# Outer products moved from VectorE to ScalarE in a selective-scan mixer, and the rectifier of a sweep moved the same way

### Which function is being tuned?

```python
dt = softplus(x_dbl[..., :dt_rank] @ W_dt.T + b_dt)
Bs, Cs = ...
A = -jnp.exp(A_log)
def step(h, inp):                       # over the 4096 tokens
    dt_t, B_t, C_t, u_t = inp
    dA = jnp.exp(dt_t[..., None] * A)
    h = dA * h + (dt_t * u_t)[..., None] * B_t[:, None, :]
    return (h, jnp.einsum('bdn,bn->bd', h, C_t))
...
def step(carry, s):                     # sweep: down, up, right, left over the image
    new = s + relu(conv1d(carry, w, b)) # 128 x 128 channels, 9 taps
    return (new, new)
```

### Which lines change?

ScalarE makes all 16 products of a block (`ON_ACT`), spread over the first six of each eight groups (`ACT_STEPS`), and VectorE none. There are six decay buffers for four, and ScalarE works four decays ahead for three. The softplus keeps its intermediate values in PSUM (`front`) and no longer in `soft_abs`; `out_proj`, `end_skip` and `make_dtu` move in the order of the groups. VectorE's initial credit on `scanned` is 8 for 4, which makes the counts in the waits larger without changing what `make_inject` and `keep` wait for. In the sweep ScalarE makes relu(conv + b) into `part` and VectorE only adds; before, VectorE added b to the whole slices once a pass and took max(conv, -b) plus that.

```diff
-ON_ACT = (2, 5, 7, 10, 12, 15)
+ON_ACT = tuple(PARTS * t + part for part in range(PARTS) for t in range(TB))
+ACT_STEPS = ((0, 1, 2), (3, 4, 5), (6, 7, 8), (9, 10, 11), (12, 13), (14, 15), (), ())
+DECAYS = 6
+LEAD = 4
...
-        decay = s.sb("decay", [C, 4, NT])
+        decay = s.sb("decay", [C, DECAYS, NT])
...
             def out_proj(U, V):
                 pe.wait_ge(gated, U + 1)
-                pe.wait_ge(front_step, STEPS * V + 8)
+                pe.wait_ge(corrected, V + 1)
...
-                        if n == 13:
+                        if n == 17:
                             out_proj(U, V)
...
-                    nc.scalar.activation(soft_abs[:, half], front[:, half], ACT.Abs, bias=bias).then_inc(front_step, 1)
                     nc.scalar.activation(soft_pos[:, half], front[:, half], ACT.Relu, bias=bias).then_inc(front_step, 1)
+                    act.wait_ge(front_step, STEPS * V + 7 + 2 * half)
+                    nc.scalar.activation(front[:, half], front[:, half], ACT.Abs, bias=bias).then_inc(front_step, 1)
...
-                nc.scalar.activation(soft_abs[:], soft_abs[:], ACT.Exp, scale=-1.0).then_inc(front_step, 1)
+                nc.scalar.activation(front[:], front[:], ACT.Exp, scale=-1.0).then_inc(front_step, 1)
...
-                nc.scalar.activation(dtu[:], soft_abs[:], ACT.Identity, bias=1.0).then_inc(front_step, 1)
+                nc.scalar.activation(dtu[:], front[:], ACT.Identity, bias=1.0).then_inc(front_step, 1)
...
-                act.wait_ge(scanned, GROUPS * U + (n + 1))
-                nc.scalar.activation(decay[:, n % 4], dt_rep[:, k], ACT.Exp,
+                act.wait_ge(scanned, GROUPS * U + ((7, 8, 3, 4, 5, 6)[n] if n < DECAYS else n + 3))
+                nc.scalar.activation(decay[:, n % DECAYS], dt_rep[:, k], ACT.Exp,
                                      scale=neg_a[:, n:n + 1]).then_inc(decayed, 1)
...
-                        if n < GROUPS - 3:
-                            make_decay(U, n + 3)
+                        if n < GROUPS - LEAD:
+                            make_decay(U, n + LEAD)
                         else:
-                            make_decay(V, n + 3 - GROUPS)
-                        if n % 8 < ACT_PRODS:
+                            make_decay(V, n + LEAD - GROUPS)
+                        for a in ACT_STEPS[n % 8]:
                             if n < 24:
-                                make_prod(U, q, n // 8 + 1, ON_ACT[n % 8])
+                                make_prod(U, q, n // 8 + 1, ON_ACT[a])
                             else:
-                                make_prod(V, vq, 0, ON_ACT[n % 8])
+                                make_prod(V, vq, 0, ON_ACT[a])
...
                         scan(U, n, q % 2)
-                        for a in (2 * (n % 8), 2 * (n % 8) + 1):
-                            if a >= DVE_PRODS:
-                                continue
-                            if n < 24:
-                                make_prod(U, q, n // 8 + 1, on_dve[a], first=(a == 0))
-                            else:
-                                make_prod(V, vq, 0, on_dve[a], first=(a == 0))
...
-                        if n == 16:
+                        if n == 20:
                             end_skip(i, U, q)
-                        if n == 20:
+                        if n == 19:
                             make_dtu(V, vq)
...
-                swept = slices(axis, slice(1, last))
-                nc.vector.tensor_scalar(swept, swept, w["sweep_b"][:, k:k + 1], None, ALU.add).then_inc(biased, 1)
...
-                        nc.vector.scalar_tensor_tensor(
-                            out=run[:, 1 - slot, g * G:(g + 1) * G, EDGE:EDGE + SIDE],
-                            in0=bank[:, g, 0:G * SIDE].rearrange("c (b l) -> c b l", b=G), scalar=neg_b[:, k:k + 1],
-                            in1=line(axis, at, g), op0=ALU.max, op1=ALU.add).then_inc(ready, 1)
+                        nc.vector.tensor_tensor(run[:, 1 - slot, g * G:(g + 1) * G, EDGE:EDGE + SIDE],
+                                                part[:, g].rearrange("c (b l) -> c b l", b=G),
+                                                line(axis, at, g), ALU.add).then_inc(ready, 1)
...
+                        act.wait_ge(convolved, done[k] + 2 * t + g + 1)
+                        nc.scalar.activation(part[:, g], bank[:, g, 0:G * SIDE], ACT.Relu,
+                                             bias=w["sweep_b"][:, k:k + 1]).then_inc(rectified, 1)
                         act.wait_ge(ready, made[k] + 2 * t + g + 3)
```

More of the change, by code:

```diff
@@ L270, in mamba_stage @@
         x_dbl = s.sb("x_dbl", [C, NT])
-        soft_abs = s.sb("soft_abs", [C, 2, NT])
         soft_pos = s.sb("soft_pos", [C, 2, NT])
         dt_rep = s.sb("dt_rep", [C, BLOCKS_OF_32, NT])
-        decay = s.sb("decay", [C, 4, NT])
+        decay = s.sb("decay", [C, DECAYS, NT])
         dtu_t = s.sb("dtu_t", [C, TB, INNER])
@@ L302, in mamba_stage @@
         dt_loaded = [s.sem(f"dt_loaded{k}") for k in range(BLOCKS_OF_32)]
-        prod_dve = s.sem("prod_dve")
         prod_act = s.sem("prod_act")
@@ L323, in mamba_stage @@
         STEPS = 13
-        DVE_PRODS = TB * PARTS - len(ON_ACT)
         ACT_PRODS = len(ON_ACT)
@@ L413, in make_inject @@
                 if k == 0:
-                    pe.wait_ge(prod_dve, DVE_PRODS * (QUADS * U + j + 1))
                     pe.wait_ge(prod_act, ACT_PRODS * (QUADS * U + j + 1))
-                pe.wait_ge(scanned, GROUPS * U + ((3, 4, 2)[n] if n < 3 else n + 2))
+                pe.wait_ge(scanned, GROUPS * U + ((7, 8, 6)[n] if n < 3 else n + 6))
                 for t in range(TB):
@@ L570, in copy_dtu @@
                 if half == 0 and not first:
-                    act.wait_ge(prod_dve, DVE_PRODS * QUADS * V)
                     act.wait_ge(prod_act, ACT_PRODS * QUADS * V)
@@ L611, in _ @@
             act.wait_ge(prepared, 1)
-            for n in range(3):
+            for n in range(LEAD):
                 make_decay(0, n)
@@ L670, in correct @@
                     dve.wait_ge(dt_stored, 16 * V)
-                nc.vector.scalar_tensor_tensor(out=dt[:], in0=dtu[:], scalar=-1.0, in1=soft_abs[:], op0=ALU.add,
+                nc.vector.scalar_tensor_tensor(out=dt[:], in0=dtu[:], scalar=-1.0, in1=front[:], op0=ALU.add,
                                                op1=ALU.subtract).then_inc(corrected, 1)
@@ L676, in make_dtu @@
                 nc.vector.tensor_tensor(dtu[:], dt[:], u[:, q % 2], ALU.mult).then_inc(dtu_ready, 1)
[L678 to L686, removed]
             def scan(U, n, v):
@@ L695, in scan @@
                 dve.wait_ge(injected, GROUPS * U + (16 + n + 1))
-                nc.vector.tensor_tensor_scan(h[:, PARTS * (b % 3) + k], decay[:, n % 4], inject[:, n % 3],
+                nc.vector.tensor_tensor_scan(h[:, PARTS * (b % 3) + k], decay[:, n % DECAYS], inject[:, n % 3],
                                              carry[:, v, n:n + 1], ALU.mult, ALU.add).then_inc(scanned, 1)
@@ L719, in end_skip @@
                                                op0=ALU.mult, op1=ALU.add).then_inc(skip_ready, 1)
-            on_dve = [at for at in range(TB * PARTS) if at not in ON_ACT]
             for half in range(2):
@@ L733, in _ @@
             dve.sem_inc(injected, 16)
-            dve.sem_inc(scanned, 4)
+            dve.sem_inc(scanned, 8)
             dve.sem_inc(weighed, 16)
@@ L746, in _ @@
             make_dtu(0, 0)
-            for at in on_dve:
-                make_prod(0, 0, 0, at, first=(at == on_dve[0]))
             with loop(mybir.EngineType.DVE) as i:
@@ L791, in keep @@
             def keep(U, n, v):
-                pool.wait_ge(scanned, GROUPS * U + (2 * n + 6))
+                pool.wait_ge(scanned, GROUPS * U + (2 * n + 10))
                 at = PARTS * (n // 2 % 3) + 2 * (n % 2)
@@ L1118, in sweep_stage @@
         run = s.sb("run", [C, 2, IMG, SIDE + 2 * EDGE])
-        neg_b = s.sb("neg_b", [C, 4])
+        part = s.sb("part", [C, 2, IMG // 2 * SIDE])
         bank = s.ps("bank", [C, 2, NT])
@@ L1123, in sweep_stage @@
         placed = s.sem("placed")
-        biased = s.sem("biased")
+        rectified = s.sem("rectified")
+        cleared = s.sem("cleared")
         block = ctx.enter_context(nc.Block())
@@ L1171, in _ @@
         def _(dve):
-            nc.vector.memset(run[:], 0.0).then_inc(biased, 1)
-            nc.vector.tensor_scalar(neg_b[:], w["sweep_b"][:], -1.0, None, ALU.mult).then_inc(biased, 1)
+            nc.vector.memset(run[:], 0.0).then_inc(cleared, 1)
             dve.sem_inc(placed, 4)
+            dve.wait_ge(cleared, 1)
             for k, (axis, d) in enumerate(PASSES):
                 dve.wait_ge(placed, 4 + done[k])
-                dve.wait_ge(biased, 2 + k)
-                last = SIDE if d > 0 else SIDE - 1
-                swept = slices(axis, slice(1, last))
-                nc.vector.tensor_scalar(swept, swept, w["sweep_b"][:, k:k + 1], None, ALU.add).then_inc(biased, 1)
```

(10 more changed lines are left out.)

### Where does the old version spend its time?

How to read it: one execution, slowest core, us unless ns; L and a number is a source line. 1 busy time by engine, 2 the same in 40 slices (tenths; PEclk the granted TensorE clock), 3 DMA queues, 4 the chain that set the end, 5 groups by cost and what they waited for, 6 DMA issues and landing times. The chain is left out here.

```text
span 8949.0 us, 159233 instructions
## 1 busy us (share of the span) xinstructions
PE 7212.1 (81%) x54781; PEld 4788.1 (54%) x54798; DVE 6055.1 (68%) x8162; ACT 4237.1 (47%) x6864; POOL 3124.2 (35%) x2280
## 2 busy tenths in 40 slices
PE   5777777777777777777776798999976799999997
PEld 2333333333333333333333445999963588888884
DVE  4999999999999999999997685212233444444443
ACT  3666666666666666666665211111121333333331
POOL 1666666666666666666665000000000000000000
PEclk8888888888888888888888999999998899999998
DMA  1111111111111111111112000000003411111116
GB/s 58 37 37 38 38 39 39 36 36 36 36 36 36 36 36 36 36 36 36 36 36 74 5 0 11 0 0 0 0 4 138 153 47 52 47 47 47 47 49 172
DMA packets 292178, 376.48 MB, mean 42 GB/s; under 512 B 59104, under 2 KB 190944, under 8 KB 287648
## 3 DMA queue, kind: packets, MB, share of 16 engines
q1 hardware_dynamic: 291776, 371.64, 13.5%
HBM read 257.70 MB, written 113.77 MB: 42 GB/s over the span
## 5 line engine op out<-in xcount | busy, mean ns | idle before, releaser
L696 DVE TENSOR_TENSOR_SCAN mamba_h<-mamba_decay,mamba_carry,mamba_inject 128x512 f32<-128x512 f32 x2048 | 2560.1, 1266 | 325.4 <-PE mamba_y_bank L428 137.6
L802 POOL TENSOR_TENSOR mamba_h<-mamba_h,mamba_c_rep 128x1024 f32<-128x1024 f32 x1024 | 2419.8, 2363 | 80.2
L418 PE MATMUL mamba_inject<-sb_ident,mamba_prod 128*128 128x128 f32 x8200 | 1452.2, 310 | 875.1 <-DVE mamba_h L696 866.0
L418 PEld LDWEIGHTS mamba_inject<-sb_ident,mamba_prod 128*128 128x128 f32 x8200 | 1056.7, 157 | 1957.7 <-DVE mamba_h L696 1427.4
L591 ACT ACTIVATE mamba_decay<-mamba_dt_rep,sb_a_log 128x512 f32<-128x512 f32 x2051 | 1461.0, 718 | 1293.6 <-DVE mamba_h L696 1283.4
L685 DVE TENSOR_SCALAR mamba_prod<-mamba_dtu_t,mamba_b_t 128x256 f32<-128x256 f32 x2570 | 1572.7, 652 | 3.7 <-ACT mamba_dtu_t L573 3.7
L1810 DVE COPY spectral_g<-spectral_g_bank 128x1024 f32<-128x1024 f32 x512 | 626.9, 1224 | 920.5 <-PE spectral_g_bank L1791 920.5
L1163 PE MATMUL sweep_bank<-sweep_run,sb_sweep 128*128 128x128 f32 x9000 | 1015.9, 275 | 49.4 <-DVE sweep_run L1184 49.4
L1791 PE MATMUL spectral_g_bank<-spectral_phi,m_stack 96*128 96x128 f32 x8192 | 1028.8, 279 | 25.3 <-DMA spectral_phi<-phi_hat 25.3
L1163 PEld LDWEIGHTS sweep_bank<-sweep_run,sb_sweep 128*128 128x128 f32 x9000 | 1015.2, 192 | 50.3 <-DVE sweep_run L1184 50.3
L1791 PEld LDWEIGHTS spectral_g_bank<-spectral_phi,m_stack 96*128 96x128 f32 x8192 | 956.2, 192 | 138.0 <-issue 138.0
(11 more groups left out here) (251 smaller groups left out, 7101.9 us busy)
## 6 DMA issues: line engine op xcount, KB each, us to landing
mamba_dt_rep<-dt_kept SPq DMA_DIRECT2D x2080, 64.0 KB, 1.9
dt_kept<-mamba_dt SPq DMA_DIRECT2D x65, 512.0 KB, 2.8
spectral_y_t<-y_within SPq DMA_DIRECT2D x33, 512.0 KB, 3.4
yhat<-spectral_z SPq DMA_DIRECT2D x33, 512.0 KB, 3.9
y_within<-spectral_y SPq DMA_DIRECT2D x520, 32.0 KB
uhat<-forward_out SPq DMA_DIRECT2D x8, 2048.0 KB, 7.6
spectral_a<-uhat SPq DMA_DIRECT2D x32, 512.0 KB, 3.9
inverse_rows<-yhat SPq DMA_DIRECT2D x8, 2048.0 KB, 11.9
```

Source lines behind the costliest of these rows:

```text
L418: mm = nc.tensor.transpose(inject[:, n % 3, C * t:C * (t + 1)], prod[:, j % 2, t, k].rearrange("p n c -> p (n c)"), consts["ident"][:])
L696: nc.vector.tensor_tensor_scan(h[:, PARTS * (b % 3) + k], decay[:, n % 4], inject[:, n % 3], carry[:, v, n:n + 1], ALU.mult, ALU.add).then ...
L802: nc.gpsimd.tensor_tensor(h[:, at:at + 2], h[:, at:at + 2], c_rep[:, j].unsqueeze(1).to_broadcast([C, 2, NT]), ALU.mult).then_inc(weighed, 1)
```

### What were the times without the change?

| what | before |
|---|---|
| median of 3 runs | 8950.05 us (8948.12 to 8955.4) |
| profiled execution's own time | 8950.79 us |
| span of the profile | 8949.0 us |
| busy in the span: PE, DVE, ACT, POOL | 7212.1, 6055.1, 4237.1, 3124.2 us |
| granted TensorE clock, mean | 0.906 of full speed |

### What happened to the run time?

The kernel now needs 1.6% less time.

The changed kernel took 8808.26 us (median; 8806.62 to 8814.21) beside 8949.61 us before: a ratio of 0.9842, 95% interval 0.9825 to 0.9859, 141 us less. It lies in the predicted range; the gain is 0.6 of the 235 us forecast.

A forecast was written before the change was run, and what follows sets the result against it. VectorE, then ScalarE, was taken to bound the mixer, TensorE the sweep. A gain of 3.2 us a tile, times 64 about 205 us, plus perhaps 30 us in the sweep, gave 8715 us, range 8600 to 8890.

The forecast's parts named there:

- VectorE sets the pace of the mixer, ScalarE takes over: In the mixer, VectorE bounds a tile at 73.3 us before; ScalarE, with 68.1 us of work, sets the pace after.
- The 40 products cost ScalarE 494 ns each, 19.8 us a tile, so its floor is 68.1 us: In the mixer, the moved products add 19.8 us to ScalarE's 48.3 us a tile, making 68.1 us.
- With decays four ahead in six buffers most of ScalarE's waits are hidden, and 1 to 3 us a tile stay: On ScalarE in the mixer, most of 4.9 us a tile of other waits is hidden; 1 to 3 us stay.
- The transposes of dtu are the chief wait that stays: In the mixer, the 1 to 3 us a tile of waits that stay fall chiefly around these transposes.
- The sweep gains about 30 us, its extra ScalarE step is hidden: In the sweep, TensorE's 2.0 us a step hides ScalarE's extra step; dropping four big bias additions gains perhaps 30 us.
- Slower, if the waits stay and the softplus chain grows by 3 us: In the mixer, ScalarE's 4.9 us of waits stay: tile 76 us, kernel about 9090 us; chance of slower 0.11.

### Why was the prediction right in direction and range, and too high in the gain?

The main cause of the measured outcome: the 40 products a tile left VectorE, which set the pace with 68.1 us of work in a tile of 73.4, and ScalarE could take them with 15.2 us more of its own. With the products all on ScalarE, but the four decay buffers and the lead of three of before, the kernel took 8714.69 us for 8950.21. The new sweep alone accounts for 37 us of that, so the products with the new softplus are worth about 198 us (235.5 - 37.5; by subtraction, not run by themselves). The softplus in PSUM did not make them: alone it took 15 us more, while its dt times u instruction on VectorE rose to 3363 ns, which in the changed kernel takes 1225. The change as it was made kept only 141 us, because its six decay buffers with a lead of four cost 94.

- *VectorE sets the pace of the mixer, ScalarE takes over.* Right about VectorE. ScalarE alone does not set the pace after: leaving out 2.4 us of its work a tile gained 0.3 us a tile. As the traces read, the tile is one loop in three stretches (any three marks of a loop add up to it; that each follows from the one before is read from the waits): 43.1 us from silu to the next-but-one tile's input, in which ScalarE works almost without a pause and the way of dt over GpSimd, VectorE and TensorE ends within a microsecond of it; 15.4 us over TensorE's convolution matmuls, the last scans and the turned products to the first scan of the next tile; 13.3 us over its first six scans and the gated y back to silu.
- *The 40 products cost ScalarE 494 ns each, 19.8 us a tile, so its floor is 68.1 us.* The term was mis-sized. ScalarE's work is 62.9 us a tile, 15.2 us more than before. 494 ns is what one product takes by itself; in a row they overlap, and three take 1.29 us. The Trainium skill, on the page "ScalarE: Activation LUTs", section "What ACT_TABLE_LOAD costs", says that back-to-back activations overlap by about 93 ns; the trace agrees, with (3 x 0.494 - 1.29) / 2 = 0.096 us.
- *With decays four ahead in six buffers most of ScalarE's waits are hidden, and 1 to 3 us a tile stay.* This is the step that failed. ScalarE waits 8.9 us a tile, among them 4.8 for scan 30 of the tile before, 2.85 for the gated y, 0.6 for the transposes of dtu. The six buffers made the first one: 32 groups are not a multiple of six, so decay 0 of a tile falls on a buffer that scan 30 of the tile before still reads, although ScalarE comes to it four steps ahead. Behind that wait stand the last four products of the next block, then their transposes and a sum on TensorE, then the tile's first scan. With four buffers, which divide 32, and a lead of three, the first scan comes 1.5 us earlier and the kernel is 94 us faster. The wait shown is 4.8 us and its price 1.5, since TensorE has other matmuls to do through nearly all of it and afterwards waits for the late products only 1.28 us. With the six buffers used in turn over four tiles, the three tiles without the wait took 70.8 us on average and the fourth 72.7, where the changed kernel takes 72.0, and 44 us came back, while the wait for the gated y grew. The rest of the 94 us belongs to that fourth start and perhaps to the lead of four, which no run changed alone.
- *The transposes of dtu are the chief wait that stays.* Wrong: 0.6 us a tile. VectorE's wait for dt (5.2 us a tile) is long, and halving it gained nothing: with one of the two GpSimd instructions for dt left out the kernel stayed at 8813.94 us.
- *The sweep gains about 30 us, its extra ScalarE step is hidden.* Right: with the new sweep alone the kernel took 37 us less.
- *Slower, if the waits stay and the softplus chain grows by 3 us.* The waits did stay, and more, but ScalarE's work was 5 us a tile smaller than forecast. The softplus alone took 15 us more, 0.2 us a tile.

The floor too high by 5 us and the waits too low by 7 us nearly cancelled: 70 us a tile was forecast, 71.8 measured. That the time lies inside the range is partly luck.

### What carries over to other kernels?

Count a ring of buffers at the wrap: one whose length does not divide the steps of a tile hands the next tile's first step a buffer that is still in use, and a deeper ring with a longer lead can then be worse than a shallow one (94 us here). When work moves to another engine, price it by the start-to-start time of the same instruction in a row, not by its duration alone. And take a long wait for what it costs only after following what the engine behind it would do with the time: here a wait of 4.8 us was worth 1.5, and halving one of 5.2 us was worth nothing.

### What did the hardware show that was not expected?

VectorE's products cost 652 ns on average because many of them met a running GpSimd instruction. In one tile of the kernel before, pairs of the same product took 0.58, 1.52 or 3.62 us, among others, by what GpSimd was doing. VectorE's timeline (start, duration), then GpSimd's, of the same moments:

```profile
2001.96 1.52 DVE L685 TENSOR_SCALAR mamba_prod<-mamba_dtu_t,mamba_b_t 128x256 f32<-128x256 f32 x2
...
2004.59 0.58 DVE L685 TENSOR_SCALAR mamba_prod<-mamba_dtu_t,mamba_b_t 128x256 f32<-128x256 f32 x2
...
2055.78 3.62 DVE L685 TENSOR_SCALAR mamba_prod<-mamba_dtu_t,mamba_b_t 128x256 f32<-128x256 f32 x2
```

```profile
2000.71 2.35 POOL L802 TENSOR_TENSOR mamba_h<-mamba_h,mamba_c_rep 128x1024 f32<-128x1024 f32 x1
...
2005.04 2.37 POOL L802 TENSOR_TENSOR mamba_h<-mamba_h,mamba_c_rep 128x1024 f32<-128x1024 f32 x1
...
2054.53 2.36 POOL L802 TENSOR_TENSOR mamba_h<-mamba_h,mamba_c_rep 128x1024 f32<-128x1024 f32 x1
2056.85 2.40 POOL L787 TENSOR_TENSOR mamba_soft_pos<-mamba_soft_pos,mamba_dtu 128x1024 f32<-128x1024 f32 x1
```

The pair that began at 2001.96 ended 0.4 us after GpSimd's instruction did (2003.06); the one at 2055.78 sat through the end of one and the whole of the next; the one at 2004.59 was all but done when the next long one began. The Trainium skill, "SBUF — State Buffer", section "SBUF: two separate sides", says that the port pair shared by VectorE and GpSimd is "an exclusive lock, not a bandwidth split", held for the whole instruction. The trace agrees: the products lose the rest of a 2.36 us instruction, not a share of speed. The instruction for dt fits as well: with both inputs in SBUF it took 2825 ns on average, with one of them in PSUM 1211 ns, even inside a GpSimd instruction, as these two lines of the changed kernel show:

```profile
2010.06 2.38 POOL L781 TENSOR_TENSOR mamba_h<-mamba_h,mamba_c_rep 128x1024 f32<-128x1024 f32 x1
```

```profile
2010.78 1.22 DVE L670 SCALAR_TENSOR_TENSOR mamba_dt<-mamba_dtu,mamba_front 128x1024 f32<-128x1024 f32 x1 [1.07 <-ACT mamba_dtu L557]
```

And make_dtu (dt times u), with both inputs in SBUF, took 1211 ns in the kernel before, where GpSimd was idle, and 3363 ns when it was moved one place earlier, beside a running GpSimd instruction (2063.49 to 2066.85, GpSimd from 2063.43 to 2065.77). So a move of one place in VectorE's order can cost or save 2 us with no change in the work.
